# A decoder megakernel on one core: scores of eight heads in one stage, spread norm steps, a rotation table by GpSimd, batchwise entry and last norm

## The chip, the cores and the metric

The kernel runs on one core of one Trainium2 chip, in float32 but for a bfloat16 mask. The metric is the device time of one execution in microseconds; lower is better. Of three executions of the kernel before, the median is 1005.56 us (1005.15 to 1006.6).

## What is computed

Three blocks, each added to its input and followed by a layer norm (`x` is 4 batches of 256 tokens of 128 numbers): a linear attention over the four batches, a cross attention to a context, and a stack of six layers. The stack takes nearly all of the time:

```python
x = _layernorm(x + _L0_attn_ref(x, ...))            # elu+1 feature maps
x = _layernorm(x + _L0_xattn_ref(x, ctx_768, ctx_768, ...))
x = _layernorm(x + _L0_ffn_ref(x, ...))
# _L0_ffn_ref:
for i in range(DEPTH):                              # 6
    x = attn_layer(shift_tokens(x), Wqkv[i], q_scale[i], k_scale[i], Wo[i]) + x
    x = ffn_layer(shift_tokens(x), ln_g[i], ln_b[i], W1[i], b1[i], W2[i], b2[i]) + x
# attn_layer: 16 heads of 64; q and k are divided by their norms, scaled and rotated by
# position; each token sees its window of 32 tokens and the window before it
q = l2norm(q) * qs
q = q * cos * scale + rotate_half(q) * sin * scale
sim = jnp.einsum('bhwie,bhwje->bhwij', bq, bk2) * QK_SCALE
attn = jax.nn.softmax(jnp.where(mask, -jnp.finfo(sim.dtype).max, sim), -1)
# ffn_layer: layer norm, x @ W1 + b1 (2 x 341 wide), a * gelu(gate), @ W2 + b2
```

## The kernel before, in words

x lies transposed in SBUF (`xk`: 128 numbers on the partitions, tokens in the free dimension). **Entry**: the first two blocks and their norms run once, over all four batches, in stages of two halves of 512 tokens (`entry_tensor`, `entry_scalar`, `entry_vector`, L304 to L500); inputs come by one DMA queue, and TensorE waits for eleven loads together (`e_load`) after its first four products. **Passes**: a pass `s` is one batch in one layer, 24 in all (s = 4 x layer + batch). Each engine has its own list of stages, `step(i)`, written out by hand and run for i = 0 to 26; a stage there is named with a lag, so in step i it works on pass i - lag. So one step holds pieces of four passes: the projections of pass i and i-1, the attention of i-1 and i-2, the end of attention and the feed-forward of i-3. Every stage waits on semaphores counted by `at(...)`.

A pass goes like this. `project` (L679) makes twelve blocks of 128 tokens x 512 columns of q, k and v in the two PSUM banks `front0` and `front1`. For the eight blocks of q and k, ScalarE squares the block (`square`), VectorE multiplies it twice by the rotation table (`rotate`, L1040 and L1044) and sums the squares by head (`sums`); `front_bank` lets the next product into the bank when VectorE has read it. GpSimd adds the two products (`combine`, L1183), VectorE makes the reciprocal norms of all 32 heads by a bit trick and three Newton rounds (`norms`, twelve small instructions in a row, L1052 to L1066), and GpSimd multiplies by them (`normalise`, L1191). TensorE turns the eight blocks (`turn`, L699), through the same two banks, and ScalarE copies them to `qk_t`.

`scores` (L703) has four stages k = 2 x par + side: a mask product of 512 columns (L710) opens the bank `scores`, then 32 tiles (8 heads x 4 windows `u`) of 64 rows by 32 columns follow. A head of a pair lies on partitions 0 to 63 or 64 to 127, and `r = 64 * par` is the same in all 32 tiles of a stage:

```python
r = 64 * par
for hh in range(8):
    for u in range(4):
        last = mm(PS[32 * u:32 * u + 32, hh * KW + KW - n:hh * KW + KW],
                  qk_t[r:r + 64, 0, hh, w * WIN:(w + 1) * WIN], qk_t[r:r + 64, 1, hh, lo:lo + n], ...
```

VectorE lowers each bank by its highest values (`lower`), ScalarE takes exp, TensorE turns the result through a bank of its own (`turn_probs`, bank `turned`), and `weigh` (L737) makes 32 tiles of the same size with the values; there the rows alternate, `r = 64 * side`, every four tiles, and the two sides go to two banks. `turn_o`, `out`, the norm of the feed-forward (`center`, `variance`, GpSimd's `root`, `spread`, `norm_x`), `gates`, `third`, `values`, `contract` and `add_feed` follow, in two `back` banks.

At the start of a layer VectorE makes the rotation table from the layer's scales (L1027), inside `rotate` of its first block. **End**: after the last step the last norm runs over halves of 512 tokens, one half after the other (`final_tensor` and its like, L514 to L555), and each half is stored by a DMA of 256 KB.

## Time and profile before

| what | value |
|---|---|
| median of three executions | 1005.56 us |
| the profiled execution's own time | 1007.06 us |
| its span, first to last instruction | 1005.2 us |
| busy PE, PEld, DVE, ACT, POOL | 929.3, 654.1, 761.9, 553.5, 461.9 us |
| mean granted TensorE clock | 0.973 |
| moved by DMA | 44.19 MB |

The span is the stretch from the first to the last instruction of the profiled execution; its own time holds 1.86 us around it. PE is the matrix engine TensorE and PEld its weight loads, DVE is VectorE, ACT ScalarE, POOL GpSimd, SP the engine whose queue issues the DMAs. A busy engine is not yet the one that bounds: matmuls overlap, and an instruction that waits for a port counts as busy. A granted clock of 1.00 is 2.4 GHz, 0.50 is 1.2 GHz.

### The profile page before, as it was taken

The numbers are of one execution on the slowest core, as the hardware profiler recorded it, in microseconds if no ns is written. First come the engines' busy times: TensorE is split into PE (matmuls) and PEld (weight loads), VectorE is DVE, ScalarE is ACT, GpSimd is POOL, SyncE is SP. The second block draws the span as 40 slices with busy tenths as digits, with TensorE's granted clock in tenths as the row PEclk, the third lists the DMA queues.
The fourth block names the chain that finished last, engine by engine and source line by source line (L and its number), as shares of the span: only waits on it lengthen the run. The fifth ranks groups of instructions, "written<-read, shape, count | busy, mean of one in ns | idle before, by whom it ended". The sixth has DMA issues, their size and how long they took to land.

```text
span 1005.2 us, 36326 instructions
## 1 busy us (share of the span) xinstructions
PE 929.3 (92%) x15792; PEld 654.1 (65%) x15792; DVE 761.9 (76%) x1553; ACT 553.5 (55%) x1017; POOL 461.9 (46%) x420
## 2 busy tenths in 40 slices
PE   5766799999999999999999999999999999999974
PEld 4452367667667767767767766676776776776753
DVE  4445877897897897797888789779779878878422
ACT  1213457556656646656755665665665665566540
POOL 0005466446446536535544644653653654565100
PEclk8978999999999999999999999999999999999995
DMA  6001012301202201202201211210212111111000
GB/s 202 1 0 38 2 40 56 85 10 40 61 24 67 81 2 40 78 8 76 71 24 35 66 45 45 61 40 23 62 45 63 42 40 41 44 40 39 3 1 21
DMA packets 26893, 44.19 MB, mean 44 GB/s; under 512 B 4432, under 2 KB 15248, under 8 KB 26736
## 3 DMA queue, kind: packets, MB, share of 16 engines
q1 hardware_dynamic: 26736, 41.87, 14.6%
q8 instruction: 126, 2.06, 0.9%
q14 instruction: 31, 0.25, 0.1%
HBM read 18.97 MB, written 0.52 MB: 19 GB/s over the span
## 4 chain that ended last, share of the span: by engine, by line
DVE 39%; PE 38%; POOL 9%; issue 7%; ACT 5%; SPq 1%; DMA 1%; DVEq 0%; POOLq 0%; ACTq 0%
DVE rope L1040 8%; PE front L699 7%; DVE ssq L1016 7%; DVE rope_b L1044 7%; PE front L692 7%; POOL rope L1183 6%; PE back L802 5%; PE weighed L750 5%; DVE negm L1074 3%; PE back L830 3%; POOL rope L1191 3%; PE back L761 3%; DVE probs L1078 2%; DVE rn_tmp L1062 2%; DVE rn_tmp L1064 2%
## 5 line engine op out<-in xcount | busy, mean ns | idle before, releaser
L1183 POOL TENSOR_TENSOR rope<-rope,rope_b 128x512 f32<-128x512 f32 x192 | 243.1, 1272 | 161.3 <-DVE rope_b L1044 161.3
L692 PE MATMUL front<-wqkv,xk 128*128 128x512 f32 x576 | 295.8, 610 | 12.1 <-DVE rope_b L1044 11.9
L1191 POOL TENSOR_TENSOR rope<-rope,rnorm 128x512 f32<-128x512 f32 x192 | 197.0, 1053 | 82.7 <-DVE rnorm L1066 78.9
L894 ACT ACTIVATE sq<-front 128x512 f32<-128x512 f32 x192 | 114.4, 596 | 199.4 <-PE front L692 199.4
L1040 DVE TENSOR_TENSOR rope<-front,rot 128x512 f32<-128x512 f32 x192 | 131.7, 686 | 42.6 <-ACT sq L894 34.2
L699 PE MATMUL front<-ident,rope 128*128 128x128 f32 x768 | 114.9, 277 | 19.5 <-POOL rope L1191 16.3
L911 ACT COPY qk_t<-front 128x512 f32<-128x512 f32 x192 | 107.8, 588 | 45.4 <-PE front L699 45.4
L692 PEld LDWEIGHTS front<-wqkv,xk 128*128 128x128 f32 x576 | 96.4, 192 | 54.1 <-issue 30.2
L1044 DVE TENSOR_TENSOR rope_b<-front,rot 128x512 f32<-128x512 f32 x192 | 130.7, 681 | 0.0
L1016 DVE TENSOR_REDUCE ssq<-sq 128x8 f32<-128x512 f32 x192 | 127.9, 677 | 0.7
L717 PEld LDWEIGHTS scores<-qk_t 64*32 64x32 f32 x6144 | 90.0, 107 | 43.5 <-issue 43.4
L1196 POOL TENSOR_TENSOR rstd<-var,minus_half 128x2 f32<-128x2 f32 x24 | 17.0, 707 | 205.3 <-DVE var L1100 205.3
L699 PEld LDWEIGHTS front<-ident,rope 128*128 128x128 f32 x768 | 87.1, 141 | 36.7 <-POOL rope L1191 28.3
L717 PE MATMUL scores<-qk_t 64*32 64x64 f32 (+1 forms) x6144 | 105.6, 215 | 0.0
L774 PEld LDWEIGHTS back<-o_t,wo 128*128 128x128 f32 x384 | 72.8, 190 | 29.2 <-issue 21.1
L774 PE MATMUL back<-o_t,wo 128*128 128x256 f32 x384 | 90.6, 379 | 0.3 <-ACT o_t L931 0.3
L750 PEld LDWEIGHTS weighed<-v_late,probs_t 64*32 64x32 f32 x3072 | 65.5, 105 | 29.4 <-issue 28.7
L750 PE MATMUL weighed<-v,probs_t 64*32 64x65 f32 x3072 | 82.2, 225 | 0.0
L750 PE MATMUL weighed<-v_late,probs_t 64*32 64x65 f32 x3072 | 81.2, 224 | 0.0
L903 ACT COPY v<-front 128x512 f32<-128x512 f32 x96 | 55.8, 582 | 39.6 <-PE front L692 39.6
L1084 DVE RECIPROCAL rsum<-weighed 128x8 f32<-128x8 f32 x96 | 19.3, 201 | 76.7 <-PE weighed L750 76.7
L802 PE MATMUL back<-xg,w 128*128 128x256 f32 (+1 forms) x288 | 71.8, 387 | 1.7 <-ACT xg L949 1.1
(174 smaller groups left out, 1357.4 us busy)
## 6 DMA issues: line engine op xcount, KB each, us to landing
v_late<-v SPq DMA_DIRECT2D x48, 390.0 KB, 3.7
wqkv<-in_wqkv SPq DMA_DIRECT2D x36, 256.0 KB, 2.7
v_late<-v SPq DMA_DIRECT2D x24, 130.0 KB, 3.6
wo<-in_wo SPq DMA_DIRECT2D x6, 512.0 KB, 4.0
w<-in_w SPq DMA_DIRECT2D x6, 341.0 KB, 3.0
w<-in_w SPq DMA_DIRECT2D x6, 192.0 KB, 2.5
qk_scale<-in_qk_scale SPq DMA_DIRECT2D x6, 128.0 KB, 4.6
o_t<-in_x_nb SPq DMA_DIRECT2D x1, 512.0 KB, 3.5
```

Of the source, the lines that this page charges most:

```text
L692: mm(bank[:, :], xk[:, b, t * P:(t + 1) * P], wqkv[:, c * CH:(c + 1) * CH], start=True, stop=True).then_inc(s_proj, 1)
L699: last = nc.tensor.transpose(bank[:, j * P:(j + 1) * P], rope[:, t, c * CH + j * P:c * CH + (j + 1) * P], ident[:, :])
L717: last = mm(PS[32 * u:32 * u + 32, hh * KW + KW - n:hh * KW + KW], qk_t[r:r + 64, 0, hh, w * WIN:(w + 1) * WIN], qk_t[r:r + 64, 1, hh, lo: ...
L750: last = mm(PO[32 * u:32 * u + 32, side, j * VW:(j + 1) * VW], probs_t[r:r + 64, g * GH + j, 32 * u:32 * u + 32], keys, start=True, stop=T ...
L774: last = mm(bank[:, 0:N], wo[:, c, :], o_t[:, c, :], start=(c == 0), stop=(c == 7), skip_group_check=True)
L802: return mm(bank[0:m, col:col + N], w1[:, w0:w0 + m], xg[:, :], start=True, stop=True, skip_group_check=True)
L894: fn(sq[:, n % 4, :], PF[front_of("project", n)][:, :], ACT.Square).then_inc(s_sq, 1)
L1016: nc.vector.tensor_reduce(ssq[:, t, c * HC:(c + 1) * HC], sq[:, n % 4, :].rearrange("p (h e) -> p h e", e=DH), AX.X, ALU.add).then_inc(s_s ...
L1040: tt(a3, x3, ta.broadcast_to([P, HC, DH]), ALU.mult)
L1044: tt(b4, x4, tb4.broadcast_to([P, HC, 2, DH // 2]), ALU.mult).then_inc(s_rmul, 1)
L1183: tt(ch, ch, rope_b[:, n % 4, :], ALU.add).then_inc(s_radd, 1)
L1191: tt(ch3, ch3, rnorm[:, t, c * HC:(c + 1) * HC].unsqueeze(2).broadcast_to([P, HC, DH]), ALU.mult).then_inc(s_rope, 1)
```

## The change

- **Scores.** Two stages instead of four. Stage `half` holds eight heads (four pairs, both sides), so two mask products and then 64 tiles, over the two banks `scores0` and `scores1`, with the row half changing every four tiles. `lower` becomes `lowest` and `shift`, four of each as before. The bank `turned` is gone: `turn_probs` goes through the two front banks, where `USES` lists all uses of a bank in the order of TensorE (last number of each entry) and `free_bank` waits for the last one.
- **Order of the chunks.** `CHUNKS` makes q and k of the first eight heads come first, so that the first half of the scores needs four turned blocks.
- **Norm.** The twelve steps of `norms` become single stages, laid between other stages of VectorE.
- **Rotation table.** Two buffers; GpSimd makes the next layer's table (`next_rotation`), and the first one in the entry.
- **Entry.** Loads over two queues (SP and ACT) with semaphores of their own; products that need only loaded data come earlier; the second block runs batch by batch, and its norm subtracts the mean by a product with `center_w`. GpSimd keeps a copy of x (`keep_x`).
- **Last norm.** It runs batch by batch at lag 4, the first three inside steps 24 to 26, with a store of 128 KB each.
- **Steps.** All lists are in another order, with projections 0 to 3 of a pass at lag 0 and LAST_LAG 4.

The core of the diff:

```diff
+        USES = [("turn_o", 2, 3, 6), ("turn", 7, 2, 0), ("project", 4, 1, 1), ("turn_o", 3, 3, 7),
+                ("project", 5, 1, 0), ("out", 0, 3, 6), ("project", 6, 1, 1), ("project", 7, 1, 0),
...
+        LAST_LAG = 4
+
+        CHUNKS = [0, 2, 1, 3, 4, 5]
+
+        def chunk(n):
+            return CHUNKS[n // 2], n % 2
...
+        def last_use(name, k, s):
+
+            j = [u[:2] for u in USES].index((name, k))
+            lag, bank = USES[j][2], USES[j][3]
+            for back in range(6):
+                for i in range(j - 1 if back == 0 else len(USES) - 1, -1, -1):
+                    p = s + lag - USES[i][2] - back
+                    if USES[i][3] == bank and used(USES[i][0], p):
+                        return USES[i][0], USES[i][1], p
+                if back and USES[j][3] == bank and used(name, s - back):
+                    return name, k, s - back
+            return None, None, None
...
+        def probs_of(k):
+
+            half, par = divmod(k, 2)
+            return probs[:, :, :, :].rearrange("p (f j two) x k -> p f two j x k", two=2, j=GH)[:, half, par]
...
+        def entry_more_loads(eng):
+            load = lambda dst, src, done: eng.dma_start(dst, src).then_inc(done, 16)
+            load(w_e[WQ], a["wq"], e_first)
+            load(ecols[:, :], a["ecols"], e_first)
+            load(w_e[WV], a["wv"], e_wv)
+            load(vb1, a["bv"].broadcast_to([P, P]), e_wv)
+            load(w_e[XK][0:DC, :], a["xwk"], e_ctx)
...
+            def entry_norm(b):
+                pe_did(f"rstd_b{b}")
+                act_did(f"yc_b{b}")
+                tt(xk[0:64, b, 0:N], of(yc, b)[0:64], ps[2 * b + 1][0:64, 0:N], ALU.mult)
+                done(tt(xk[64:P, b, 1:N + 1], of(yc, b)[64:P], ps[2 * b + 1][64:P, 0:N], ALU.mult))
...
+        def rotation_table(pool, layer):
+            nc.gpsimd.tensor_tensor(rot[:, layer % 2, :, :], rot_base[:, :, :], qk_scale[:, :].unsqueeze(1).broadcast_to([P, NT, 4 * DH]),
+                                    ALU.mult).then_inc(s_rot, 1)
...
+            def keep_x(b):
+
+                pool.wait_ge(e_dve, E_DVE.index(f"x_b{b}") + 1)
+                if b > 0:
+                    pool.wait_ge(e_kept, 2 * b)
+                nc.gpsimd.tensor_copy(x_in[0:64, b, :], xk[0:64, b, 0:N]).then_inc(e_kept, 1)
+                pool.wait_ge(e_kept, 2 * b + 1)
+                nc.gpsimd.tensor_copy(x_in[64:P, b, :], xk[64:P, b, 1:N + 1]).then_inc(e_kept, 1)
...
             entry_loads(sp)
             load(0, "qks")
-            for c in range(6):
+            for c in CHUNKS:
                 load_wqkv(0, c)
+            sp.wait_ge(e_dve, E_DVE.index("x1") + 1)
             for what in ("wo", "w1", "w2", "cols", "b2"):
...
-            def scores(s, k):
-
-                par, side = divmod(k, 2)
-                if k == 0:
-                    pe.wait_ge(s_qkt, at(8, s, 7))
-                if k > 0 or live(plus(s, -1)):
-                    pe.wait_ge(s_shifted, at(4, s, k) - 1)
-                mm(PS[:, :], identb[:, :], mask_q[:, side, :], start=True, stop=False, skip_group_check=True)
-                r = 64 * par
-                for hh in range(8):
-                    for u in range(4):
-                        w = window(side, u)
-                        lo = max(w - 1, 0) * WIN
-                        n = (w + 1) * WIN - lo
-                        last = mm(PS[32 * u:32 * u + 32, hh * KW + KW - n:hh * KW + KW],
-                                  qk_t[r:r + 64, 0, hh, w * WIN:(w + 1) * WIN], qk_t[r:r + 64, 1, hh, lo:lo + n],
-                                  start=False, stop=(hh == 7 and u == 3), skip_group_check=True)
+            def scores(s, half):
+
+                pe.wait_ge(s_qkt, at(8, s, 4 * half + 3))
+                free_bank("scores", half, s)
+                for par in range(2):
+                    mm(PS[par][:, :], identb[:, :], mask_q[:, :], start=True, stop=False, skip_group_check=True)
+                for j in range(GH):
+                    hh = GH * half + j
+                    for side in range(2):
+                        for par in range(2):
+                            r = 64 * par
+                            for u in range(4):
+                                w = window(side, u)
+                                lo = max(w - 1, 0) * WIN
+                                n = (w + 1) * WIN - lo
+                                end = (2 * j + side + 1) * KW
+                                last = mm(PS[par][32 * u:32 * u + 32, end - n:end],
+                                          qk_t[r:r + 64, 0, hh, w * WIN:(w + 1) * WIN], qk_t[r:r + 64, 1, hh, lo:lo + n],
+                                          start=False, stop=(j == GH - 1 and side == 1 and u == 3), skip_group_check=True)
                 last.then_inc(s_scores, 1)
...
+            def final_center(s):
+                b = batch(s)
+                pe.wait_ge(f_sum, b + 1)
+                bank = free_bank("final", 0, s)
+                mm(bank[:, 0:N], center_w[:, :], fy[:, b, :], start=True, stop=True, skip_group_check=True).then_inc(f_center, 1)
...
+            def norm_step(s, k):
 
                 bits = lambda ap: ap.bitcast(mybir.dt.int32)
                 y, z, mh, tmp = rnorm[:, :, :], ssq_c[:, :, :], minus_half_ssq[:, :, :], rn_tmp[:, :, :]
-                done = lambda k: dve.wait_ge(s_rn, at(NORM_STEPS, s, k))
...
+                if k == 0:
+                    dve.wait_ge(s_ssq, at(8, s, 7))
+                    tsc(z, ssq[:, :, :], 1e-24, None, ALU.max).then_inc(s_rn, 1)
+                    tsc(mh, ssq[:, :, :], 1e-24, -0.5, ALU.max, ALU.mult).then_inc(s_rn, 1)
+                    return
+                dve.wait_ge(s_rn, at(NORM_STEPS, s, k))
+                if k == 1:
+                    if live(s - 1):
+                        dve.wait_ge(s_rope, at(8, s, 7) - 8)
+                    tsc(bits(y), bits(z), 1, None, ALU.logical_shift_right).then_inc(s_rn, 1)
+                elif k == 2:
+                    tsc(bits(y), bits(y), -1.0, RSQRT_MAGIC, ALU.mult, ALU.add).then_inc(s_rn, 1)
+                elif k % 3 == 0:
                     tt(tmp, y, y, ALU.mult).then_inc(s_rn, 1)
-                    done(3 * n + 4)
+                elif k % 3 == 1:
                     tt(tmp, tmp, mh, ALU.mult).then_inc(s_rn, 1)
-                    done(3 * n + 5)
+                else:
                     stt(out=y, in0=tmp, scalar=1.5, in1=y, op0=ALU.add, op1=ALU.mult).then_inc(s_rn, 1)
...
+            def lowest(s, k):
+
+                half, par = divmod(k, 2)
+                dve.wait_ge(s_scores, at(2, s, half))
+                nc.vector.tensor_reduce(negm[:, k, :, :], blocks(PS[par]), AX.X, ALU.max, negate=True).then_inc(s_negm, 1)
+
+            def shift(s, k):
                 dve.wait_ge(s_negm, at(4, s, k))
-                if live(plus(s, -1)):
...
+            def final_sum(s):
+                b = batch(s)
+                dve.wait_ge(s_x2, at(1, s, 0))
+                tt(fy[0:64, b, :], xk[0:64, b, 0:N], x_in[0:64, b, :], ALU.add)
+                tt(fy[64:P, b, :], xk[64:P, b, 1:N + 1], x_in[64:P, b, :], ALU.add).then_inc(f_sum, 1)
...
+            def final_norm(s):
+                b = batch(s)
+                dve.wait_ge(f_spread, b + 1)
+                dve.wait_ge(f_sq, b + 1)
+                tt(x_in[:, b, :], fxc[:, b, :], bank_of("final", 0)[:, N:2 * N], ALU.mult).then_inc(f_out, 1)
...
+            def next_rotation(s):
+
+                if batch(s) == 1 and has_next(s):
+                    pool.wait_ge(s_qks, (layer_of(s) + 2) * 16)
+                    if live(s - 2):
+                        pool.wait_ge(s_rmul, at(8, s - 2, 7))
+                    rotation_table(pool, layer_of(s) + 1)
```

The order of instructions at three places. First TensorE, in a steady step around the attention's output product (`back<-o_t,wo`); `front<-wqkv,xk` is a projected block, L710 and L784 are the mask, L717 and L795 the score tiles. Before:

```order
L692 MATMUL front<-wqkv,xk 128x512 x2
L761 MATMUL back<-ident,o 128x128 x4
L710 MATMUL scores<-mask_q,identb 128x512
L717 MATMUL scores<-qk_t 32x64 x32
L692 MATMUL front<-wqkv,xk 128x512
L774 MATMUL back<-o_t,wo 128x256 x4
L692 MATMUL front<-wqkv,xk 128x512
L774 MATMUL back<-o_t,wo 128x256 x4
L692 MATMUL front<-wqkv,xk 128x512
L710 MATMUL scores<-mask_q,identb 128x512
```

And in the change (the rows that go on alternate in the same way, up to 64 tiles):

```order
L768 MATMUL front<-wqkv,xk 128x512
L850 MATMUL back<-o_t,wo 128x256 x4
L768 MATMUL front<-wqkv,xk 128x512
L850 MATMUL back<-o_t,wo 128x256 x4
L768 MATMUL front<-wqkv,xk 128x512
L784 MATMUL scores<-mask_q,identb 128x512 x2
L795 MATMUL scores<-qk_t 32x32
L795 MATMUL scores<-qk_t 32x64 x3
L795 MATMUL scores<-qk_t 32x32
L795 MATMUL scores<-qk_t 32x64 x11
```

Before, a stage of 32 tiles stands on either side of the output product; now nothing stands between the mask's two products and 64 tiles.

Second VectorE, from the row `var<-back` (the variance of the feed-forward norm) through the norm steps (`rn_tmp`, `rnorm`). Before:

```order
L1100 TENSOR_SCALAR var<-back 128x2
L1074 TENSOR_REDUCE negm<-scores 128x8
L1078 TENSOR_TENSOR probs<-scores,negm 128x8x64
L1052 TENSOR_SCALAR ssq_c<-ssq 128x64
L1053 TENSOR_SCALAR minus_half_ssq<-ssq 128x64
L1057 TENSOR_SCALAR rnorm<-ssq_c 128x64
L1059 TENSOR_SCALAR rnorm<-rnorm 128x64
L1062 TENSOR_TENSOR rn_tmp<-rnorm 128x64
L1064 TENSOR_TENSOR rn_tmp<-rn_tmp,minus_half_ssq 128x64
L1066 SCALAR_TENSOR_TENSOR rnorm<-rn_tmp,rnorm 128x64
L1062 TENSOR_TENSOR rn_tmp<-rnorm 128x64
L1064 TENSOR_TENSOR rn_tmp<-rn_tmp,minus_half_ssq 128x64
```

In the change:

```order
L1165 TENSOR_SCALAR rnorm<-rnorm 128x64
L1210 TENSOR_SCALAR var<-back 128x2
L1167 TENSOR_TENSOR rn_tmp<-rnorm 128x64
L1179 TENSOR_REDUCE negm<-scores 128x8
L1169 TENSOR_TENSOR rn_tmp<-rn_tmp,minus_half_ssq 128x64
L1171 SCALAR_TENSOR_TENSOR rnorm<-rn_tmp,rnorm 128x64
L1185 TENSOR_TENSOR probs<-scores,negm 128x4x128
L1167 TENSOR_TENSOR rn_tmp<-rnorm 128x64
L1169 TENSOR_TENSOR rn_tmp<-rn_tmp,minus_half_ssq 128x64
L1171 SCALAR_TENSOR_TENSOR rnorm<-rn_tmp,rnorm 128x64
L1217 TENSOR_TENSOR xn<-xc,back 128x256
L1167 TENSOR_TENSOR rn_tmp<-rnorm 128x64
```

The four instructions of the norm that have one input in SBUF now stand ahead of `var<-back`; the products with two (L1167 to L1171) follow it, mixed with the work on the scores.

Third GpSimd, one step from the sum (`rope<-rope,rope_b`) through the root (`rstd`) and the products with the norms (`rope<-rope,rnorm`). Before:

```order
L1191 TENSOR_TENSOR rope<-rope,rnorm 128x512 x6
L1183 TENSOR_TENSOR rope<-rope,rope_b 128x512
L1191 TENSOR_TENSOR rope<-rope,rnorm 128x512
L1183 TENSOR_TENSOR rope<-rope,rope_b 128x512
L1191 TENSOR_TENSOR rope<-rope,rnorm 128x512
L1183 TENSOR_TENSOR rope<-rope,rope_b 128x512 x5
L1196 TENSOR_TENSOR rstd<-var,minus_half 128x2
L1183 TENSOR_TENSOR rope<-rope,rope_b 128x512
```

In the change:

```order
L1328 TENSOR_TENSOR rope<-rope,rope_b 128x512
L1349 TENSOR_TENSOR rstd<-var,minus_half 128x2
L1328 TENSOR_TENSOR rope<-rope,rope_b 128x512 x2
L1336 TENSOR_TENSOR rope<-rope,rnorm 128x512 x4
L1328 TENSOR_TENSOR rope<-rope,rope_b 128x512 x2
L1336 TENSOR_TENSOR rope<-rope,rnorm 128x512 x2
L1328 TENSOR_TENSOR rope<-rope,rope_b 128x512
L1336 TENSOR_TENSOR rope<-rope,rnorm 128x512
```

Behind the root stood one sum and then the products; now two sums stand there, and the later products are mixed with the sums of the next pass.

## Rows read from the trace of the kernel before

**Rows 1.** The page of the profile, busy time by engine:
```profile
PE 929.3 (92%) x15792; PEld 654.1 (65%) x15792; DVE 761.9 (76%) x1553; ACT 553.5 (55%) x1017; POOL 461.9 (46%) x420
```

**Rows 2.** Stretches: us, busy PE, PEld, DVE, ACT, POOL, granted clock, DMA:
```profile
349.20:494.60 145.40, 142.95 (x2593) 101.64 (x2592) 120.84 (x251) 89.39 (x165) 75.78 (x69) 1.00 0.17 47
...
970.00:1005.00 35.00, 18.66 (x58) 12.67 (x58) 8.38 (x16) 5.94 (x9) 2.54 (x3) 0.63 0.04 16
```

**Rows 3.** Chain of waits, two steady steps: start us, us, what:
```profile
288.94 1.03 PE scores L717 x64
289.96 1.05 PE front L692 x2
...
292.75 0.86 PE front L692 x2
...
564.28 0.79 PE weighed L750 x53
```

**Rows 4.** Timeline of PE, first turn of a steady step:
```profile
560.59 0.55 PE L699 MATMUL front<-ident,rope 128*128 128x128 f32 x3 [0.57 <-POOL rope L1191]
```

**Rows 5.** Groups by line: busy us, mean ns of one, idle before:
```profile
L1062 DVE TENSOR_TENSOR rn_tmp<-rnorm 128x64 f32<-128x64 f32 x72 | 16.2, 226 | 2.5
...
L1196 POOL TENSOR_TENSOR rstd<-var,minus_half 128x2 f32<-128x2 f32 x24 | 17.0, 707 | 205.3 <-DVE var L1100 205.3
```

**Rows 6.** One line's instructions: count, ns min/median/max, first and last start:
```profile
L1027 DVE TENSOR_TENSOR rot<-rot_base,qk_scale x6: 683/1430/1431, 72.6 to 786.1; 128x512 f32<-128x512 f32 x6
...
L1052 DVE TENSOR_SCALAR ssq_c<-ssq x24: 184/837/841, 90.5 to 919.0; 128x64 f32<-128x64 f32 x24
```

**Rows 7.** Timeline of POOL, and of DVE, at the fourth layer's table:
```profile
493.92 1.04 POOL L1191 TENSOR_TENSOR rope<-rope,rnorm 128x512 f32<-128x512 f32 x1
494.92 1.28 POOL L1183 TENSOR_TENSOR rope<-rope,rope_b 128x512 f32<-128x512 f32 x1
496.28 1.37 POOL L1191 TENSOR_TENSOR rope<-rope,rnorm 128x512 f32<-128x512 f32 x1
...
495.31 1.43 DVE L1027 TENSOR_TENSOR rot<-rot_base,qk_scale 128x512 f32<-128x512 f32 x1
```

**Rows 8.** Chain of waits, the entry up to the first rotation:
```profile
20.02 3.60 PE front L320 x16
...
35.41 2.58 PE back L358 x16
...
38.92 2.03 DVE x_in L464 x2
...
44.84 1.15 PE front L369 x4
...
50.76 2.30 DVE probs L483
...
73.28 0.69 DVE rope L1040
```

**Rows 9.** Timeline of DVE: first rotation of the third and of the last pass:
```profile
133.09 0.69 DVE L1040 TENSOR_TENSOR rope<-front,rot 128x512 f32<-128x512 f32 x1 [2.15 <-ACT sq L894]
...
896.20 0.69 DVE L1040 TENSOR_TENSOR rope<-front,rot 128x512 f32<-128x512 f32 x1 [0.84 <-ACT sq L894]
```

**Rows 10.** Chain of waits: the table of the second layer:
```profile
204.53 1.36 DVE rot L1027
```

**Rows 11.** Chain of waits at the end: last pass and last norm:
```profile
966.59 0.42 DVE xk L1095
...
971.33 0.43 DVE xn L1107
...
980.41 0.50 DVE xk L1134
...
1002.05 0.69 DVE rope L550
```

**Rows 12.** DMA issues: the stores, KB each, us to landing:
```profile
out_t<-rope SPq DMA_DIRECT2D x2, 256.0 KB, 2.0
```

975 lines of the change are left out of this document (516 added, 459 removed).

## The prediction

> **What bounds the kernel now.** I read the page first, then the stretches, then the chain of waits of a steady step, and last the entry and the end. The page gives TensorE as busy for 929.3 of 1005.2 us and VectorE for 761.9 [rows 1]; the reader should distrust such a mean, since entry and end are in it. In four steady steps (145.4 us) TensorE is busy for 142.95 us and VectorE for 120.84, at full clock [rows 2]. The rotation tables start at 204.5 us for the second layer [rows 10] and at 786.1 us for the last [rows 6], so sixteen steps take 581.6 us, 36.35 us each; TensorE works 35.7 of them and VectorE 30.2. TensorE's own work is the bound. Its one visible wait is 0.57 us ahead of the first turned block, for GpSimd's product with the norms [rows 4]. At the end it is another picture: in the last 35 us TensorE is busy for 18.66 at a mean clock of 0.63, between its two levels of 1.2 and 2.4 GHz [rows 2], and a chain of small steps from engine to engine sets the time. The entry is such a chain too: its first rotation comes at 73.3 us [rows 8].
>
> **1. Scores, per step.** A stage of 32 tiles takes 1.03 us and a `weigh` stage of 32 tiles of nearly the same size 0.79 us [rows 3]. The tiles differ in one thing: in `weigh` the row half and the bank alternate every four tiles, in `scores` they do not. The new stages alternate as `weigh` does, so I take its price: 4 x 1.03 before, 4 x 0.79 now, a gain of 0.96 us. Bounds: nothing gained (the old rate), and 0.96. The mask products stay four. Two stages fewer mean two changes between whole-array and tile work fewer; a block projected behind a score stage takes 1.05 us instead of 0.86 [rows 3], 0.19 more, and the entry of a stage costs a little too, so I take 0.25 us each, 0.5 in all (bounds 0.2 and 0.6).
>
> **2. Norm steps, per step.** The 0.57 us wait goes if the norms are ready in time. Ahead of `weigh` nothing waits for them; behind it `turn` 0 does, over GpSimd's first product. But the nine products that remain (226 ns each [rows 5]) now run while GpSimd has its root of 0.7 us and two sums of 1.28 us to do [rows 5, 7]; before, GpSimd had only one sum there, and then waited. What that costs is in the trace. The rotation table, an instruction of VectorE with both inputs in SBUF, took 683 ns once, with GpSimd idle, and 1430 ns in the median [rows 6]; at 495.31 us it ends 0.54 us after GpSimd's sum, and GpSimd's product behind it takes 1.37 us, the one ahead of the sum 1.04 [rows 7]. Each engine held the other up. The first norm instruction shows the same: 184 ns at least, 837 in the median [rows 6], behind the one sum. The products have both inputs in SBUF as well. I lay the new step out from these durations, TensorE back to back: the second half's scores start at 8.2 us of the step, `variance` at 12.2, `gates` at 18.2, `turn` 0 at 19.1, the other half's scores at 27.5, the last turned output at 33.8. The norm products start at 12.7 and unhindered end at 16.7, with GpSimd's first product at 17.8, so that `turn` 0 has 1.3 us to spare. But two of them are held by a sum of 1.28 us each, less what VectorE fills with score work, and the last ends some 2 us later than it would; TensorE then meets `gates` and `turn` 0 late by 0.3 us each. I take +0.6 us. Bounds: 0 (all in VectorE's free 4 to 6 us a step), and the whole root and both sums, 0.7 + 2 x 1.28 = 3.3 us.
>
> The Trainium skill (SBUF — State Buffer, Who interferes with whom) says that a VectorE instruction with two SBUF inputs contends with a GpSimd one that reads SBUF, and that the later one blocks fully. It speaks against spreading these steps; the 1430 ns against 683 agree with it.
>
> Per step: -0.96 - 0.5 - 0.57 + 0.6 = -1.43 us, a step of 34.9 us. It holds for 21 steps: two between the third pass and the fifth, sixteen in the steady stretch, three to the last pass. **-30 us.**
>
> **3. The table.** It leaves VectorE (1.43 us a layer, of a step in which that engine has 6 us free) for GpSimd, which is busy 75.78 of 145.4 us [rows 2] and has a gap there; nothing waits for it for a step. Cost and gain nothing. If GpSimd's gap were gone, it would push the sums by 1.3 us in five steps, 6 us at most.
>
> **4. Order and lags, filling and emptying the pipeline.** The first block of a pass is projected earlier within a step, and its feed-forward ends at about the same place, so a pass takes some 4 us longer from end to end, but the first steps overlap sooner. The first rotation of the first pass stands at 73.28 us, that of the third at 133.09 [rows 8, 9]: 59.8 us for two steps. Laid out by the new lists, that of the second can start behind the first turn (22 to 23 us), and that of the third after the eight sums and norms of the second pass: about 51.5 us, -8.3. From the last pass's first rotation at 896.20 us to its x at 980.9 [rows 9, 11] is 84.7 us; in the new order 87, +2.3. **-6 us**, bounds -12 and +4.
>
> **5. Entry.** From its start to the first rotation 73.3 us [rows 8]. First scores at 20.02 us: they waited for the eleven loads and, on VectorE, for sums that now need one instruction less per block; I get 13.4. From there to the end of the first norm at 40.9 us it is 20.9 us. There the chain runs through TensorE's products of the context, the last from 35.41 to 38.0 [rows 8], not through the roots; those products now come before, the subtraction on VectorE goes, and the halves overlap: 14.7. From 40.9 to the cross scores at 44.84 VectorE added three biases; now one: 2.4. From 44.84 to 73.28, 28.4 us, with softmax over all four batches before the first turn (2.30 us at 50.76) and the last products and copies in a row: batchwise it is the first batch's chain of about 7 us and the last one's of about 11, and the first rotation 2 us behind: 20. The sum is 50.5; with waits for the later batches that I cannot see, 52. **-21 us**, bounds -13 (only the reordered products and loads) and -25. GpSimd's eight copies of x (`keep_x`) lie under the first projections; if not, about 4 us.
>
> **6. End.** From x at 980.9 us to the last instruction at 1002.7 plus the store, 24.3 us [rows 11, 12]. Now the first three batches are done in earlier steps, and the last is one of 256 tokens. The same chain in the last pass ran from 966.59 to 971.75 us [rows 11], 5.2 us, and a store of 256 KB lands in 2.0 [rows 12]: 7.4 us. **-17 us**, bounds -14 and -18.
>
> **Sum.** -30 - 6 - 21 - 17 = -74 us. Against the profiled execution: span 1005.2 - 74 = 931, its own time 1007.06 - 74 = 933. The median of the three executions is 1005.56, 1.5 below that execution's own time, so on the median it is 1005.56 - 74 = **932 us**.
>
> **Rivals.**
> - *The spreading is free* (0.15). VectorE has time, and no wait reaches TensorE: +0.6 falls away, 21 x 0.6 = 13: **919 us**. For it: the 4 to 6 us. Against it: the 1430 ns.
> - *Tiles do not overlap by row halves* (0.12), the change of stages does nothing but save switches: 22 x 0.96 = 21: **953 us**. For it: 32 tiles with four column groups already share the array. Against it: 0.79.
> - *The port decides* (0.06). Products and sums take turns through the whole chain, and TensorE waits for all of it: 3.3 instead of 0.6, 21 x 2.7 = 57: **989 us**. This is the skill's rule at its worst.
> - *The batchwise entry gains only its reordered half* (0.06), as one waiting batch holds the engine's queue for the next: 8 us at the entry and 6 at the filling: **946 us**.
> - *The front banks become the bound, and it is slower* (0.04). `turn_probs` loses its own bank, so the two front banks hold 24 uses a step instead of 20, and by my layout several come within 0.1 to 0.2 us of the copy that frees them. If every turned block waits as the first did, 0.57 us [rows 4], that is 8 x 0.57 = 4.6 us a step, 21 x 4.6 = 96: **1028 us**. It decides from 74 / 21 = 3.5 us a step, six such waits. Against it: with some 3 us for each of eight projected blocks of q and k and 1.3 to 1.7 us for the other uses, two banks are taken for 23 us of 35.
>
> The Trainium skill (TensorEngine Tiling, Key Properties) says that only a change of tiling mode drains the array, and not another tile in the same mode; no run here shows a switch of rows alone.
>
> **How the numbers follow.** The forecast has 0.57, its own range is 913 to 947 (port 0 to 1.2 a step, entry and filling by half their bounds). With the rivals at 919, 946 and 953 inside, 0.90 of the chances lie in **909 to 959**, with some of each spilling over; 989 and 1028 are left out. About 0.2% is what a measurement of this kernel can tell from no change. Faster 0.95, same 0.01, slower 0.04: only the banks, or the port together with another miss, reach back to 1005.
>
> **What would show it.** Right: a score stage of 64 tiles near 1.6 us behind two masks; products of the norm with a median well above 226 ns; table-to-table distance of 4 x 34.9 = 140 us; the first rotation near 52 us; the last store within 8 us of the last sum of x. Wrong: score tiles at 2.1 us; idle time of TensorE on the banks that ScalarE copies, over 2 us a step; VectorE idle less than 2 us a step; a first rotation after 60 us.

## The result, and the profile after

The changed kernel takes 947.33 us (945.96 to 948.48, four runs), the kernel before 1005.71 beside it: a ratio of 0.9418, 95% interval 0.9402 to 0.9434. It is faster by 58 us where the prediction said 74. 947 lies inside the stated range of 909 to 959, and at the edge of the forecast's own 913 to 947. The profiled execution took 947.93 us with a span of 946.1, so the span fell by 59.1 us.

The page, busy time by engine, answers [rows 1]; the stretch of four steady steps and three groups by line answer [rows 2, 5]:

```profile
PE 886.1 (94%) x15804; PEld 620.8 (66%) x15804; DVE 760.8 (80%) x1558; ACT 565.4 (60%) x1033; POOL 470.5 (50%) x440
```

```profile
389.70:530.37 140.67, 136.54 (x2594) 96.70 (x2593) 121.78 (x248) 90.76 (x165) 76.21 (x70) 1.00 0.17 49
```

```profile
L1167 DVE TENSOR_TENSOR rn_tmp<-rnorm 128x64 f32<-128x64 f32 x72 | 26.4, 367 | 0.2
...
L1169 DVE TENSOR_TENSOR rn_tmp<-rn_tmp,minus_half_ssq 128x64 f32<-128x64 f32 x72 | 17.0, 236 | 1.7
...
L1171 DVE SCALAR_TENSOR_TENSOR rnorm<-rn_tmp,rnorm 128x64 f32<-128x64 f32 x72 | 36.9, 512 | 2.5
```

TensorE is still busy for nearly the whole steady stretch, but more idle time stands in it than before: four steps last 140.67 us and 4.1 of them it does not work, against 2.5 in [rows 2]. All 4.1 are the gaps told below.

The best way to say where 59 us went is to cut both spans at the same events, the first rotation (`rotate`, the product into `rope`) of chosen passes, and the last sum of x. Every number is the start of such an instruction on VectorE's timeline:

| from ... to | before | after | difference | forecast |
|---|---|---|---|---|
| start to first rotation of pass 0 | 73.28 | 59.58 | -13.7 | -21 |
| to that of pass 2 | 59.81 | 53.70 | -6.1 | -8.3 |
| to that of pass 23, 21 steps | 763.11 | 728.74 | -34.4 | -30 |
| to the end of the last sum of x | 84.7 | 96.1 | +11.4 | +2.3 |
| to the end | 24.3 | 8.0 | -16.3 | -17 |

Steps and end came out near their terms. The entry is 7.6 us late (first rotation at 59.6 us, where 52 was forecast), the filling 2.2 us, the emptying of the pipeline 9.1 us, and the steps gave 4 us more than forecast.

The filling's 2.2 us have a cause of their own. Its first step, from the first rotation of pass 0 to that of pass 1, lasts 25.05 us here; in four variants further down that leave these stages as they are (**phase**, **rows**, **split**, **nofinal**) it lasts 22.4 to 22.5. The rows below give the stretch, busy PE, PEld, DVE, ACT, POOL and the granted clock (the last three figures are clock, DMA share and GB/s); the first two are of the changed kernel, the third is of **phase**:

```profile
59.58:84.63 25.05, 16.76 (x28) 5.05 (x26) 17.38 (x37) 7.15 (x13) 14.57 (x14) 0.78 0.03 8
73.90:80.70 6.80, 5.46 (x6) 1.79 (x6) 4.10 (x16) 1.54 (x3) 3.15 (x4) 0.50 0.00 0
65.03:87.55 22.52, 13.90 (x28) 4.34 (x26) 17.22 (x38) 7.16 (x13) 12.60 (x12) 0.92 0.03 9
```

From 74.8 us on the records of the projected blocks take 1.06 us instead of 0.59, at a granted clock of 0.50; TensorE had been busy for 8.65 of the 14.32 us before. Where that stretch at 0.50 is missing, the two steps of the filling take 51.1 to 51.2 us (**phase**, **rows**, **nofinal**), and 51.5 was forecast.

**A steady step, inside.** In a steady step the chain of waits runs along TensorE alone. The new stages in it (start us, us, what):

```profile
552.93 0.43 PE scores L784 x2
553.36 1.40 PE scores L795 x73
...
560.65 0.79 PE weighed L826 x53
...
562.03 0.86 PE front L768 x2
```

A stage of 64 tiles takes 1.40 us, where two of 32 took 2 x 1.03 [rows 3]. The mean step between the rotations of pass 4 (180.86 us) and pass 20 (739.43) is 34.91 us, the number that was forecast (34.9). But the steps are not alike: seven of the sixteen are 33.9 to 34.4 us long, the others up to 36.6. Before, they were 36.2 and, with a table, 36.8. What stretches them stands on TensorE's timeline (start us, us, instruction, in brackets the idle time before it and what ended it):

```profile
253.34 0.22 PE L826 MATMUL weighed<-v,probs_t 64*32 64x65 f32 x1
254.47 0.24 PE L826 MATMUL weighed<-v_late,probs_t 64*32 64x65 f32 x1 [0.92 <-issue]
254.48 0.30 PE L826 MATMUL weighed<-v,probs_t 64*32 64x65 f32 x2
...
261.76 0.34 PE L795 MATMUL scores<-qk_t 64*32 64x64 f32 x17 [1.30 <-issue]
```

Inside a `weigh` stage, three records before its end, TensorE stands still for 0.92 us, and the profile shows nothing that it waits for (`issue`). Thirteen such gaps of 0.4 to 1.3 us, 12.3 us in all, lie in the sixteen steps: six in the first half's score stage (6.2 us), five in the third `weigh` stage, one in the fourth and one in `turn_probs`. The kernel before has none over 0.35 us there that is put down to issue. The gaps step backwards through the stage: 101 of the 128 records of a score stage stand before the one at 261.76, 93 before that at 470.57, 84 before that at 680.59, each six steps after the last. That is the mark of something that counts instructions and not data. The DMA part of the page names a candidate (first row), and two windows show it beside the gap at 254.47: 247.6 to 252.0 us in the second group of rows, 252.0 to 253.2 in the third.

```profile
q8 instruction: 126, 2.06, 0.9%
```

```profile
DMA packets 270, 0.93 MB, mean 211 GB/s; under 512 B 47, under 2 KB 47, under 8 KB 270
...
q1 hardware_dynamic: 270, 0.93, 75.7%
...
v_late<-v SPq DMA_DIRECT2D x2, 390.0 KB, 4.0
```

```profile
q8 instruction: 1, 0.02, 5.7%
```

Over the run, 126 packets of 16 KB carry instructions, and TensorE has 31,608 loads and products in the records, some 251 for each packet; in sixteen steps there are 83 packets, 5.2 a step. They come 3.4 to 11.5 us apart, 6.3 in the median. Here none starts between 241.0 and 252.0 us; from 248.0 on the copies of `v` into `v_late` fill the DMA engines, and the next one starts as the last of their packets run out. 2.5 us after its start TensorE goes on. All thirteen gaps end 2.2 to 2.9 us after the start of such a packet. The Trainium skill (Runtime: NRT & Kernel Launch, Instruction fetch mechanics) says that an engine's instructions are refilled in blocks of 16 KiB, 256 instructions, over a DMA queue of their own, and that this is mostly hidden. The size agrees with the packets here. Hidden they are only in part: behind 70 of the 83 packets no such gap follows, behind 13 one does.

**The entry**, on VectorE's timeline (variances and products of the first norm, by half):

```profile
24.04 0.16 DVE L530 TENSOR_SCALAR evar<-weighed 128x4 f32<-128x4 f32 x1 [2.16 <-PE weighed L350]
27.07 1.05 DVE L534 TENSOR_TENSOR x_in<-rope_b,back 128x512 f32<-128x512 f32 x1 [2.87 <-PE back L314]
28.04 0.16 DVE L530 TENSOR_SCALAR evar<-weighed 128x4 f32<-128x4 f32 x1
31.46 1.06 DVE L534 TENSOR_TENSOR x_in<-rope_b,back 128x512 f32<-128x512 f32 x1 [3.26 <-PE back L314]
```

The second half's variance has no idle time before it: it stood in the queue behind the first half's product, which waited 2.87 us for TensorE. Only then could GpSimd take the second root.

### The profile page after: what moved, and what is told of

It reads as the page before. It is cut to its first block, busy times and chain, and to the rows that moved or that the text cites. A ratio compares the mean times of both kernels' runs of the same rounds, so it can differ in the third digit from the quotient of the medians.

```text
span 946.1 us, 36495 instructions
## 1 busy us (share of the span) xinstructions
PE 886.1 (94%) x15804; PEld 620.8 (66%) x15804; DVE 760.8 (80%) x1558; ACT 565.4 (60%) x1033; POOL 470.5 (50%) x440
## 4 chain that ended last, share of the span: by engine, by line
PE 81%; issue 4%; DVE 4%; POOL 1%; ACT 1%; POOLq 0%; DVEq 0%
PE front L768 24%; PE front L775 9%; PE back L850 9%; PE weighed L826 8%; PE scores L795 7%; PE back L878 6%; PE front L807 5%; PE back L837 4%; PE back L930 3%; PE scores L784 2%; PE back L857 2%; PE back L871 1%; PE back L863 1%; POOL rope L1336 1%; DVE rope_b L1148 1%
## 5 line engine op out<-in xcount | busy, mean ns | idle before, releaser
L1012 ACT COPY qk_t<-front 128x512 f32<-128x512 f32 x192 | 111.2, 592 | 97.4 <-PE front L775 97.4
L768 PEld LDWEIGHTS front<-wqkv,xk 128*128 128x128 f32 x576 | 93.9, 193 | 54.2 <-issue 22.8
L826 PE MATMUL weighed<-v_late,probs_t 64*32 64x65 f32 x3072 | 83.2, 224 | 6.4 <-issue 6.2
L826 PE MATMUL weighed<-v,probs_t 64*32 64x65 f32 x3072 | 84.2, 225 | 2.3 <-issue 2.3
L795 PEld LDWEIGHTS scores<-qk_t 64*32 64x32 f32 x6144 | 63.4, 105 | 29.7 <-issue 29.7
L795 PE MATMUL scores<-qk_t 64*32 64x64 f32 (+1 forms) x6144 | 72.4, 222 | 8.1 <-issue 8.1
L878 PE MATMUL back<-xg,w 128*128 128x256 f32 (+1 forms) x288 | 77.9, 395 | 0.7 <-DVE x_in L1262 0.6
L1179 DVE TENSOR_REDUCE negm<-scores 128x8 f32<-128x512 f32 x96 | 65.5, 682 | 4.7 <-PE scores L795 4.5
```

The source lines that it names most:

```text
L768: mm(bank[:, :], xk[:, b, t * P:(t + 1) * P], wqkv[:, c * CH:(c + 1) * CH], start=True, stop=True).then_inc(s_proj, 1)
L795: last = mm(PS[par][32 * u:32 * u + 32, end - n:end], qk_t[r:r + 64, 0, hh, w * WIN:(w + 1) * WIN], qk_t[r:r + 64, 1, hh, lo:lo + n], star ...
L826: last = mm(PO[32 * u:32 * u + 32, side, j * VW:(j + 1) * VW], probs_t[r:r + 64, g * GH + j, 32 * u:32 * u + 32], keys, start=True, stop=T ...
L878: return mm(bank[0:m, col:col + N], w1[:, w0:w0 + m], xg[:, :], start=True, stop=True, skip_group_check=True)
```

## The experiments

All are the changed kernel with the edit shown, except one that edits the kernel before. Times of different groups of runs were taken beside the kernel before, which stood at 1005.2 to 1006.1 us.

**split.** Are the gaps waits for instructions? Two score stages of 32 tiles in place of one of 64:

```
-    go(project, i, 1, 7)
-    go(scores, i, 2, 1)
+    go(scores, i, 2, 1, 0)
+    go(project, i, 1, 7)
+    go(scores, i, 2, 1, 1)
```

(and likewise around `project` 3 for the first half; the masks stay in part 0).

> The changed kernel with each score stage of 64 tiles cut in two stages of 32 (rows and banks still alternate), one projected block between the two. Theory A, instructions arrive in blocks of 256 and TensorE uses up a block inside a dense tile stage: the 'issue' gaps of 0.7 to 1.3 us inside the score stages (8 of the 13 in sixteen steps, 8.5 us) go, those inside the third weigh stage stay; two more changes between tile and whole-array work cost 0.2 to 0.5 us a step; net -0.3 to +0.1 us a step, total 941 to 950 us. Theory B, the gaps are not instructions but missing records or waits on data: they stay inside the score tiles, and the step gets 0.2 to 0.5 us longer, 952 to 958 us.

Measured: 973.02 us, ratio 0.9674 (0.9643 to 0.9705). Theory A was right on the gaps: four in the third `weigh` stage are left and one of 0.46 us in a score stage. (The expectation counts eight gaps of 8.5 us in the score stages of the changed kernel; the trace has six of 6.2 us.) Theory A was badly wrong on the price. An undisturbed step lasts 35.55 us instead of 33.87. The chain of waits:

```profile
549.21 0.78 PE scores L796 x38
549.99 1.07 PE front L768 x2
...
552.07 0.49 DVE hid L1228
552.56 0.14 issue
552.70 1.53 PE back L932 x6
```

A stage of 32 alternating tiles takes 0.78 us, as `weigh` does, so the prediction's price for it holds. But two of them are 1.56 and one of 64 is 1.40: some 0.17 us belong to the stage, not to its tiles. The block projected behind one takes 1.07 instead of 0.86. These two terms are some 0.35 us a cut of the 0.84 measured. In the first half most of the rest is a wait behind VectorE's `hidden_third`, as the rows show; where it goes in the second half was not followed.

**phase.** The sharper test of the same: shift the stream by 64 instructions and change nothing else.

```
     pe.wait_ge(e_xq, 2 * 16)
+    for k in range(16):
+        mm(ps[2][:, 0:1], center_w[:, :], mean_w[:, 0:1], start=True, stop=True, ...)
```

> The changed kernel with 16 matmuls of one column (64 TensorE instructions, two loads and two products each) put into the entry, where TensorE waits for the first roots; their result is not used. Theory A, blocks of 256 instructions: every gap inside a dense tile stage comes 64 instructions, 32 tile records, earlier in its stage: those with 123, 101 and 116 records before them in a score stage at 91, 69 and 84, those with 61, 53 and 44 in the third weigh stage at 29, 21 and 12. Some gaps at the edges come or go. Theory B, waits on data or missing records: the gaps stay at the same records. Time 946 to 951 us in both (up to 2.5 us of it at the entry).

Measured: 952.53 us, ratio 0.9469 (0.9436 to 0.9501); the small matmuls cost the entry 5.5 us at the first rotation, more than the 2.5 allowed for. At the second it is 2.9, since the step between has the higher clock shown above. The gap in the score stage behind pass 11's first rotation, 116 records in, is now 84 in; the one behind pass 5's, 123 in, is now 91 in:

```profile
229.89 0.32 PE L797 MATMUL scores<-qk_t 64*32 64x64 f32 x15 [0.78 <-issue]
```

The fall is 32 records both times, as forecast. Behind the sixteen steps it is the same: a score stage's gap at 121 records is now at 89, a `weigh` stage's at 59 now at 27. The forecast that every gap comes back missed: in the sixteen steps the score gaps due at 91 and 84 came, those due at 74, 69, 61 and 52 did not; of the five due in the third `weigh` stage one came, 0.3 us long, at 22 records where 21 were due; and new ones came at places that had been outside the score stage (115, 106, 121 and 98 records). In no run with whole score stages does such a gap stand before record 79 of 128, so a boundary early in the stage seems to cost nothing. Where a gap stands is set by the count of instructions; whether one appears is not set by it alone. The two idle times of `weigh` in the last steps, 0.48 and 1.07 us, stayed where they were in every variant: they are waits for data.

**spaced.** Does the copies' traffic hold the packet up?

```
-    for dst, src in (...three pieces of v_late...):
+    for k, (dst, src) in enumerate((...)):
+        if k > 0:
+            sp.wait_ge(s_vlate[buf], 48 * (s // 2) + 16 * k)
         sp.dma_start(dst, src).then_inc(s_vlate[buf], 16)
```

> The changed kernel with the three copies of v to v_late, which SyncE issues in one go in every step (0.9 MB of small rows, 4 to 5 us of all DMA engines), issued one after another, each when the one before has landed. In the trace of the changed kernel TensorE's 16 KB instruction packets come every 6 to 7 us, but one that falls due while these copies run comes only behind them (240.8, then 252.0 us; 277.4, then 288.2), and the gap inside a dense tile stage follows it. Theory A1, the instruction packet stands behind the copies' packets: with spaces between them it gets through, the gaps inside the tile stages fall from 12.3 us in sixteen steps to below 5, steps of 33.9 to 34.3 instead of 34.9 us, total 930 to 938 us. Theory A2, a dense stage simply uses up a block faster than any packet can come: the gaps stay, 946 to 949 us. Spacing ends the copies some 5 us later than now; the weigh stages need them some 30 us later, so nothing waits.

Measured: 937.8 us, ratio 0.9327 (0.9301 to 0.9352), 1% below the changed kernel. All gaps in the third `weigh` stage are gone. The packets that preceded them now start earlier in TensorE's list. For the one at 252.0 us, whose counterpart here starts at 249.58, the figures of a stretch count the weight loads (x, second pair) up to it, first in the changed kernel, then here:

```profile
0.00:252.00 252.00, 221.91 (x3285) 146.66 (x3286) 188.32 (x385) 129.19 (x242) 119.00 (x120) 0.95 0.19 53
0.00:249.58 249.58, 218.40 (x3239) 145.22 (x3250) 187.49 (x383) 127.93 (x241) 117.74 (x119) 0.96 0.18 52
```

That is 36 loads earlier; for the other four it is 35 to 81. So the copies do hold these packets up. Five gaps in the score stage stay, at the same records as before, 0.6 to 1.1 us long, and one in `turn_probs`:

```profile
258.75 0.44 PE L797 MATMUL scores<-qk_t 64*32 64x64 f32 x27 [0.67 <-issue]
```

Some 1 us of the 9.5 gained is the first step of the filling, 24.10 us at a clock of 0.83. The mean step is 34.44 us, between the two theories: A1 holds for `weigh`, not for the scores.

**pieces** and **pieces_roots.** The weight loads broken up too, each piece behind the one before:

```
+    def in_pieces(layer, sem, parts):
+        for k, (dst, src) in enumerate(parts):
+            sp.dma_start(dst, src).then_inc(sem, 16)
+            if layer > 0:
+                sp.wait_ge(sem, 16 * (len(parts) * layer + k + 1))
```

> The kernel with the spaced copies, and the loads of the next layer's weights in pieces as well (each block of wqkv, w1 and w2 in two, wo in four), each piece issued when the one before has landed. In the run with spaced copies the gaps in the third weigh stage are gone and five in the score stages are left (0.6 to 1.1 us, behind instruction packets that start when the third copy, w1 or two blocks of wqkv have just ended). If any transfer of 1.3 us and more can hold a packet up: two to four of the five go or shrink, the step falls from 34.4 to 34.0 to 34.3 us, total 930 to 936 us. If the rest is the density of the score stage itself: five gaps stay, 936 to 939 us. If the pieces make SyncE late: waits on weights appear, over 940 us.

> The same with the entry's variances ahead of its products. In the runs before, that edit brought 2.6 to 2.8 us at the first rotation, but with the spaced copies nothing at the end (937.8 and 938.0 us), since the gaps fell elsewhere. If the gaps are fewer now: 2 to 3 us below the run without it, 927 to 934 us; if not, the same as it.

Measured: 939.91 us, ratio 0.9354 (0.9334 to 0.9375), and 936.5, ratio 0.9323 (0.93 to 0.9347). Five or six gaps stay in the score stage, up to 1.3 us. So finer transfers did not help there; either a stage that uses up a block in 1.4 us outruns the packets, or their request comes late, and no run here tells which. Against **spaced** neither is clearly faster.

**before_spaced.** The same edit of the copies in the kernel before.

> The kernel before the change, with the spaced copies alone. Its trace shows no gap of TensorE put down to issue over 0.35 us in sixteen steady steps, though it reads the same instruction blocks beside the same copies. If the cost of the copies belongs to the dense stages of 64 tiles: 1004 to 1007 us, no difference. If the copies cost every order of this kernel something: 1 to 1.5% less, 990 to 997 us.

Measured: 1005.79 us, ratio 1.0002 (0.9989 to 1.0016). The copies cost the old order nothing, though there too spacing lets packets start up to 76 weight loads earlier. So a late packet alone makes no gap. The expectation put it down to the dense stages of 64 tiles, but the gaps that the spacing removed stood in the third `weigh` stage, whose 0.79 us are the same in both orders. What in the new order makes a late packet cost time was not tried.

**rows.** What does the alternation give by itself?

```
-    for j in range(GH):
-        hh = GH * half + j
-        for side in range(2):
-            for par in range(2):
+    for par in range(2):
+        for j in range(GH):
+            hh = GH * half + j
+            for side in range(2):
```

> The changed kernel with the 64 tiles of a score stage in the old order, first 32 tiles of the lower row half into one bank, then 32 of the upper row half into the other. If the alternation of row half and bank gives the rate: a stage of 64 tiles takes 2.06 us (2 x 1.03) instead of 1.40, +1.3 us a step, the gaps inside the score stages shrink by 0.3 us (less dense), total 970 to 976 us. Rival, one stage instead of two gives the rate whatever the order: 1.4 to 1.5 us, total 947 to 950 us.

Measured: 956.53 us, ratio 0.95 (0.947 to 0.9531). Neither expectation: the stage lasts 1.81 us.

```profile
520.47 1.81 PE scores L795 x97
...
522.90 0.44 PE front L807 x4
```

So from 2 x 1.03 us, one stage in place of two takes 0.25, and the alternation 0.41 more. Row half and bank change together in this edit; which of the two gives the rate was not tried. An undisturbed step is 34.7 us, 0.83 longer, which is 2 x 0.41. The seven gaps left are 0.4 to 0.8 us, 4.0 us together: in a slower stage TensorE waits less for its instructions, which gives back some of the loss.

**together.** The norm steps in one piece behind `norm_x`, as the old order had them.

```
+    go(norm_step, i, 1, 0)
...
+    go(norm_step, i, 1, 11)
```

> The changed kernel with the twelve norm instructions in one piece behind norm_x, as before the change, instead of spread over the step. If spreading is what took the wait off turn 0: the last norm instruction ends some 2 us later, GpSimd's first product too, and turn 0 makes TensorE wait 1 to 2 us a step, 35.9 to 37 us a step, total 968 to 990 us. If the meeting of VectorE's products with GpSimd's sums costs TensorE the 0.6 us a step that the prediction took, the products fall from 0.37 and 0.51 us on average to 0.23 us and part comes back: 955 to 965 us. If the rest of the new order gives enough room anyway: 946 to 949 us.

Measured: 966.67 us, ratio 0.9612 (0.9592 to 0.9632), 19 us above the changed kernel. The third group and the first turn of a step:

```profile
L1171 DVE SCALAR_TENSOR_TENSOR rnorm<-rn_tmp,rnorm 128x64 f32<-128x64 f32 x72 | 16.2, 226 | 2.5
```

```profile
431.00 0.33 PE L775 MATMUL front<-ident,rope 128*128 128x128 f32 x1 [0.86 <-POOL rope L1336]
```

In one piece no product meets a sum of GpSimd, 226 ns instead of 512 in the mean, and TensorE waits 0.86 us in each step. Spread, they are held up, and TensorE does not wait. An undisturbed step takes 35.05 us instead of 33.87. The five gaps of the third `weigh` stage are gone here too, though the copies go out at once as before, which is why 21 steps of 1.2 us more came to 19 us.

**roots.** VectorE's queue in the entry:

```
-    "var0", "x0", "var1", "x1",
+    "var0", "var1", "x0", "x1",
```

> The changed kernel with VectorE's queue in the first norm of the entry as var0, var1, x0, x1 instead of var0, x0, var1, x1. If the second half's root waits only because its variance sits behind x0, which waits for TensorE's products with the first root (27.1 us): the second half of x is done at 29 to 30 us instead of 32.5, the first rotation at 56.5 to 57.5 us instead of 59.6, total 944 to 945 us. Rival: the second root is late for GpSimd's or TensorE's sake, and x1 stays within 0.5 us: 947.

Measured: 942.82 us, ratio 0.9367 (0.9342 to 0.9392). The second product now starts at 28.70 us instead of 31.46:

```profile
25.26 0.16 DVE L530 TENSOR_SCALAR evar<-weighed 128x4 f32<-128x4 f32 x1 [0.81 <-PE weighed L350]
26.94 1.08 DVE L534 TENSOR_TENSOR x_in<-rope_b,back 128x512 f32<-128x512 f32 x1 [1.51 <-PE back L314]
28.70 1.05 DVE L534 TENSOR_TENSOR x_in<-rope_b,back 128x512 f32<-128x512 f32 x1 [0.69 <-PE back L314]
```

The first rotation comes at 56.80 us, 2.8 earlier, and the total is 4.5 us lower, somewhat more than was expected. With the spaced copies as well it made no difference at the end:

> Both edits, the spaced copies and the entry's variances ahead of its products. If they add up: 2.8 us below the run with spaced copies alone, first rotation at 56.8 us, total 927 to 935 us. If the copies were not the cause: 943 to 945 us.

Measured: 938.02 us, ratio 0.9327 (0.931 to 0.9344), with the first rotation at 56.97 and that of the last pass at 834.16, where **spaced** had 59.57 and 833.83. Half of what the entry gained is gone one pass later: the step to the next first rotation takes 25.48 us at a mean clock of 0.71, against 24.10 at 0.83 in **spaced**. Some of the rest went into longer gaps, 7.4 us in place of 6.8 up to the last pass. So this pair does not show that the two edits fail to add up.

**nofinal.** Is the emptying slow because of the last norms in its steps?

```
-    if PASSES - B <= i - lag < PASSES:
+    if i - lag == PASSES - 1:
```

> The changed kernel without the last norm of the first three batches (their stages in the last three steps and their outputs are left out; the last batch's stay). It tells what these stages cost the steps that empty the pipeline: from the last pass's first rotation to its x 96.2 us instead of 84.7 before the change, where 87 was forecast. If the stages that stand in TensorE's queue ahead of the last gates and turns are the cause: 89 to 92 us there, total 940 to 943 us. If they lie in free time: 95 to 96.5 us, total 946 to 949 us, and the rest comes from the longer way of a pass.

Measured: 945.14 us, ratio 0.9401 (0.9384 to 0.9418). The kernel leaves out the last norm and the output of the first three batches. From the last pass's first rotation at 837.36 us to the end of its x at 933.40 it is 96.0 us, as with them. But that does not show that these stages lie in free time. A `weigh` stage starts 38.3 us after the rotation, 2.2 us earlier than with them (40.5); the next scores start at 45.4, 1.0 us later (44.4). In between stand an instruction gap of 1.21 us and a stretch at half the clock, where the changed kernel has 1.00:

```profile
878.60:882.00 3.40, 3.30 (x14) 2.59 (x12) 0.41 (x1) 0.65 (x2) 1.90 (x2) 0.50 0.02 5
```

So the last norms hold TensorE up by 2 us or more, and here other losses took their place.

**table.** The rotation table on VectorE again.

```
     if n == 0 and batch(s) == 0:
+        dve.wait_ge(s_qks, (layer_of(s) + 1) * 16)
+        rotation_table(layer_of(s))
         dve.wait_ge(s_rot, layer_of(s) + 1)
```

> The changed kernel with the rotation table of a layer computed by VectorE again, ahead of the layer's first rotation, instead of by GpSimd a layer ahead. By the prediction the move costs and gains nothing: within 0.2% of the changed kernel, 945 to 949 us. Rival: one pass in four starts its rotations 0.7 to 1.4 us later (in the trace before the change the tables lengthened such a step from 36.2 to 36.8 us), so 0.5 us in each of five steps, and 1 to 4 us at the entry, where GpSimd now has it ready: 948 to 953 us.

Measured: 988.87 us, ratio 0.9833 (0.9812 to 0.9853), 41 us above the changed kernel, and far from both expectations. This edit did more than it was meant to. SyncE's timeline of it, and below it that of the changed kernel at the same place:

```profile
181.56 0.34 SPq L640 DMA_DIRECT2D qk_scale<-in_qk_scale  x1
181.94 2.80 SPq L636 DMA_DIRECT2D wqkv<-in_wqkv  x6
```

```profile
146.04 0.59 SPq L643 DMA_DIRECT2D qk_scale<-in_qk_scale  x1
149.19 27.93 SPq L639 DMA_DIRECT2D wqkv<-in_wqkv  x6
```

The load of the next scales stands ahead of the six loads of `wqkv` in SyncE's queue and waits for the table. With the table made only when it is used, the loads of the weights are issued 33 us later, and TensorE waits:

```profile
186.33 1.19 PE L765 MATMUL front<-wqkv,xk 128*128 128x512 f32 x1 [8.50 <-issue]
```

Four such waits, 32.6 us together, are most of the 41. The clock adds to it: from 178 to 190 us the granted clock is 0.57 in the mean, and the block above takes 1.19 us. What the place of the table costs by itself, this run cannot say.

## Why the prediction was right, and where not

**Scores, part 1.** The mechanism held: the alternation brings the rate of `weigh`, and the tiles cost 0.78 us per 32 where they stand alone. The size was low: 4 x 1.03 to 2 x 1.40 is -1.32 us a step where -0.96 was put, since 64 tiles share what each stage costs once. In all, an undisturbed step fell from 36.23 to 33.87, -2.36: -1.32 by the stages, -0.57 by the wait, and a remainder of -0.47. It is close to the -0.5 put for the two changes of stage, but no run measures it by itself. The **rows** run settles the rival that the alternation does nothing: without it 0.83 us a step are gone.

**Norm steps, part 2.** The wait of 0.57 us went. The step that failed is "TensorE then meets `gates` and `turn` 0 late by 0.3 us each. I take +0.6 us": it is 0. VectorE pays, by the means of the three groups 3 x (141 + 10 + 286) ns = 1.3 us a pass, and the longest product took 1217 ns, so the rule of the Trainium skill (SBUF — State Buffer, Who interferes with whom) on such pairs shows here. Against it stands the first norm instruction, 783 ns in the mean before and 195 now, which gives 0.6 us back. And VectorE is idle for 4.7 us a step in the four steady ones, and turned blocks waited for GpSimd's products 0.5 us in the whole run. The indicator was wrong too: the median product stayed at 218 to 226 ns, and only the mean rose. The rival "the spreading is free" was right in mechanism, and not in its 919 us, since it knew no gaps.

**The gaps** are what no part had: 33.87 against 34.91 is +1.04 us a step. The thirteen gaps themselves are 0.77 of it; the rest lies nearly all in the same steps, as time in which TensorE is recorded as busy. Other idle time of TensorE is under 0.5 us in the sixteen steps, so the rivals at 989 us (the port) and 1028 us (the front banks) had no part in it. The step of 34.9 us was right by luck, by two errors that cancel: a gain 0.9 larger, 1.0 with the tables (below), and a new loss of 1.0.

**The table, part 3.** "Cost and gain nothing": the steps that hold a table were 0.55 us longer before (36.78 against 36.23); now the only one of them without a gap lasts 34.02, 0.15 above the shortest. That is some 2 to 2.5 us over the run. That the instruction had a price on the path was there to be read in the old rotations' starts.

**Filling and emptying, part 4.** Filling: -6.1 of -8.3, and the missing 2.2 is the stretch at half the clock, not the order; with the two steps behind it, -11.3 of -11.2. Emptying is the larger miss: +2.3 was put, +11.4 measured. The last norms are 2 us of it or more, by **nofinal**. The gaps at 846.69 and 853.97 us are 2.2 us long; in **spaced** 0.73 us of them are left, and the stretch takes 95.4 us instead of 96.1, so they cost less than their length. What remains reads from the same events of the last pass, counted from its first rotation: its score stages stand at 44.4 and 56.1 us (before 40.2 and 43.2, 48.1 and 53.1), its `out` at 76.9 (before 66.7). So a pass takes a longer way through the new order, 10 us longer up to `out`; in the steady steps TensorE does other work meanwhile, in the last ones it has none. Which pair of stages costs most was not tried.

**Entry, part 5.** First scores at 13.74 us (13.4 put). From there to the end of the first norm 18.8 instead of 14.7: **roots** shows 2.8 of these 4.1 to be VectorE's queue, a variance behind a product. To the cross scores at 36.15 us 3.6 instead of 2.4, as all four batches' queries wait for the whole norm. From there 23.4 instead of 20 and a margin of 1.5. Pass 0's x is ready at 47.7 us, on VectorE's timeline, but its first projection stands in TensorE's queue behind the fourth batch's last products (56.27 us) and starts at 56.8. That place in the queue was forecast; the four batches, 3.4 us apart, took longer to get there.

The rival at 946 us, one waiting batch holding the engine's queue for the next, is nearest in number, and at the entry in kind as well: it gave -13, and -13.7 was measured. Its loss of the whole filling did not come true (-6.1 was measured), and the emptying, which made up the difference, stood in no rival.

**End, part 6.** 8.0 us against 7.4, with these rows (start us, us, what; the first is GpSimd's root, under a helper's line):

```profile
941.45 0.74 POOLq L40
942.19 0.04 issue
942.23 1.24 PE back L918 x4
943.47 0.02 issue
943.49 0.42 DVE x_in L1262
```

## What to carry to other kernels

Price a stage as a fixed part and a part per tile before stages are merged or cut: here 0.17 us and 0.61 us per 32 tiles. Even so, cutting one in two cost 0.84 us, where 0.1 to 0.25 was expected. When a dense run of small instructions grows, set its instructions against the stream's packets and against the bulk copies that run beside them; three copies issued one after another instead of at once gave 1%. Before two runs are compared in a stretch where TensorE often waits, put their granted clocks side by side: here that explains differences of 1 to 3 us which looked like those of the order. And in each engine's queue look at what stands behind an instruction that waits, for that is where the entry lost 2.8 us and a misplaced table 33.

## What the runs showed of the hardware

- TensorE can run out of instructions: gaps of 0.4 to 1.3 us, most of them inside a stage of 256 instructions in 1.40 us or one of 128 in 0.79, each ending 2.2 to 2.9 us after the start of a 16 KB instruction packet. Where such a gap came again with 64 instructions put in front, it stood 32 tile records earlier (four times; a fifth, short one 31).
- Copies of 0.9 MB issued at once held an instruction packet up: it started as they ran out, and with the copies spaced it and its like started 35 to 81 weight loads earlier. Spacing removed all gaps in the third `weigh` stage and one of six in the score stage. In the old order packets were held up as well, without a gap.
- Tiles of 64 x 32 by 64: 1.40 us for 64 with row half and bank alternating together, 1.81 without; 0.78 us for 32 with it, 1.03 without.
- The same first step of the filling took 22.4 to 22.5 us at a mean granted clock of 0.92, 24.10 at 0.83, 25.05 at 0.78 and 25.48 at 0.71, in runs of the same stages.
